# A state space scan on tiles of 4 states x 32 channels, scanned in place in PSUM, inside a fused attention, feed-forward and Mamba kernel

## Chip, cores and metric

One core of one Trainium2 chip runs the whole program in one launch. The metric is the device time of that launch in microseconds (us); each version was run three times and its median is used. All data is fp32. TensorE, VectorE, ScalarE, GpSimd and the DMA issuer SyncE run their own instruction lists and meet at semaphores. In rows of the profile they are called PE (PEld for its weight loads), DVE, ACT, POOL and SP.

## What is computed

x has 2 batches x 1024 steps x 256 channels. Four blocks follow, each with a layer norm before it and a residual after it: a gated delta-rule attention with 16 heads, a feed-forward block (256 to 1024 to 256, silu gate), a Mamba block with 512 inner channels and 16 states, and the feed-forward block again. The change touches only the Mamba block:

```python
xn = rmsnorm(x) * norm_w;  x_inner, z = split(xn @ in_proj.T)
u  = silu(causal_conv4(x_inner) + conv_b)              # 512 channels
x_ssm = u @ x_proj.T                                   # 16 B, 16 C, 1 dt per step
dt = softplus(x_ssm[..., -1:] * dt_w + dt_b)           # 512 channels
h  = exp(dt * A) * h + (dt * u) * B                    # per channel and state, along time
y  = sum over the 16 states of (h * C)  +  D * u
out = (y * silu(z)) @ out_proj.T + residual
```

## The kernel before

Channels lie on the 128 partitions, time along the free dimension. Time is cut in segments of 512, so Mamba is worked in 4 units u (2 segments x 2 batches). After the attention, which is not touched, `all_over` waits for all engines. Then every engine runs a `tail_...` function, in which `tail_drive` merges streams of steps by hand-written times: `scan(u)` (64 items, item i at 100(u+1) + 100 i/64), `front(u)` (norm, projections, convolution, x product and dt of unit u, 44 steps at the places `FRONT_AT[u]`), `ffn(w)` (26 steps at `FFN_AT`), and `close`. The places are only an order: within one engine, a step with a lower number is issued first. `EARLY_AT` places the first feed-forward tile inside the attention. There are 8 feed-forward tiles, 4 before Mamba and 4 after it; most run between scan items.

One scan item is one state of one tile of 128 channels (512 = 4 tiles, 16 states: 64 items per unit). Its steps:

- `decay` (L1900, ScalarE, exp at L1909): exp(dt*A) into one of three PSUM banks; it runs two items ahead and waits for `h_set` of the scan three items back, which frees the bank.
- `feed` (L2004, GpSimd, L2011): dBu = dtu * B for a pair of items (128x1024), two pairs ahead; it waits for `hc_set`, the C product of three pairs back.
- VectorE `scan` (L1691): `tensor_tensor_scan` reads the bank and dBu and writes h to an SBUF tile `hs` (L1705), one 128x512 instruction an item. After each pair one 128x1024 product hc = hs * C (L1712), with both inputs in SBUF.
- `carry_out` (L1915, L1919, ScalarE): in units 0 and 1 the last column of h is kept for the next segment, one small copy a pair.
- `gather` (L1519, TensorE): hc times the identity `eye`, accumulated into a y bank, 2 products of 128x512 a pair (L1522).
- `gate` (L1678, L1684, VectorE): y * silu(z), 4 products a unit; `out_product` and `add_out` (L1530, L1689) follow in the next unit's items 3 to 6.
- SyncE `fetch` (L2058): each state's B and C rows are broadcast from DRAM over 128 partitions, one 256 KB load each, 64 loads a unit, with 4 buffers each.

In `front`, dt comes from `dt_row`, a row of x_ssm that goes out to DRAM and returns broadcast (L2049, L2051); ScalarE makes softplus in two halves of two channel tiles (L1883 to L1895), VectorE ends it (L1674), GpSimd multiplies by u (`dtu`, L1995).

Of the kernel before, what the change touches and what calls it, by code (L numbers as in the profile page):

```python
# [6 lines left out]
F32 = mybir.dt.float32  # L7
# [5 lines left out]
P = 128  # L13
# [74 lines left out]
    [3192.7, 3192.7, 3251.8, 3277.3, 3307.7, 3310.7, 3310.7, 3310.7, 3310.7, 3310.7, 3324.4, 3324.4, 3326.1,  # L88
     3342.2, 3345.1, 3345.1, 3350.8, 3361.7, 3390, 3403.3, 3403.3, 3403.3, 3589.5, 3592.5, 3610.3, 3746.8],
# [4 lines left out]
class Tally:  # L94
# [8 lines left out]
    def after(self, units):  # L103

        return Tally(self.sem, self.per, self.before + self.per * units)
# [53 lines left out]
def hybrid_block(nc, a, out):  # L159
    ctx = ExitStack()  # L160
    with ctx:
# [133 lines left out]
        rk_set, rq_set = tally("rk_set"), tally("rq_set")  # L295
# [8 lines left out]
        kR_turned, kRT_set = tally("kR_turned", 2), tally("kRT_set", 2)  # L304
# [3 lines left out]
        pred_full, d_set = tally("pred_full", NC), tally("d_set", NC)  # L308
        outer_full, within_full, s_set = tally("outer_full", NC), tally("within_full", 2), tally("s_set", NC)
# [4 lines left out]
        wo_full, x_added = tally("wo_full", 4), tally("x_added", 4)  # L314
# [976 lines left out]
        DEEP = 4  # L1291
        AHEAD, LEAD, BACK = 3, 2, 2
# [3 lines left out]
        HALF = ITEMS // 2  # L1296
        DT2 = DT // 2
        PAIRS = ITEMS // DT2
        HALF_P = PAIRS // 2
# [12 lines left out]
        m_A = sm("m_A", [P, DT, NS])  # L1312
# [7 lines left out]
        dtv = [sm(f"dtv{i}", [P, DT, SEG]) for i in range(2)]  # L1320
        dtu = [sm(f"dtu{i}", [P, DT, SEG]) for i in range(2)]
        diag_d = sm("diag_d", [P, DT, P])
        carry = sm("carry", [P, NB, ITEMS])
        Bn = [sm(f"Bn{i}", [P, SEG]) for i in range(DEEP)]
        Cn = [sm(f"Cn{i}", [P, SEG]) for i in range(DEEP)]
        dBu = [sm(f"dBu{i}", [P, DT2, SEG]) for i in range(AHEAD)]
        hs = [sm(f"hs{i}", [P, DT2, SEG]) for i in range(BACK)]
# [26 lines left out]
        b_in = [tally(f"B{i}_in") for i in range(DEEP)]  # L1354
        c_in = [tally(f"C{i}_in") for i in range(DEEP)]
        dA_set, dBu_set, h_set = tally("dA_set"), tally("dBu_set"), tally("h_set")
        hc_set, gathered, carry_set = tally("hc_set"), tally("gathered"), tally("carry_set", PAIRS)
        y_gated, out_full, m_added = tally("y_gated", DT2), tally("out_full", KT), tally("m_added", KT)
# [11 lines left out]
        def item_of(i):  # L1370

            half, r = divmod(i, HALF)
            return half, r // DT2, half * DT2 + r % DT2, r % DT2

        def row_loaded(sems, k):

            return sems[k % DEEP].sem, 16 * (k // DEEP + 1)

# [73 lines left out]
        def tail_tensor(pe):  # L1452
# [10 lines left out]
            def front(u):  # L1463
                cols = columns(ORDER[u])
                if u == 0:
                    pe.wait_ge(mamba_loaded.sem, 10 * 16)
# [52 lines left out]
            def gather(u, p):  # L1519
                pe.wait_ge(*hc_set.at(u * PAIRS + p))  # L1520
                for jj in range(DT2):
                    m = pe.matmul(psum[Y_BANKS[jj]][:, :], eye[:, :], hc[(u * PAIRS + p) % BACK][:, jj, :], start=False,  # L1522
                                  stop=p % HALF_P == HALF_P - 1, skip_group_check=True)
                m.then_inc(gathered.sem)

            def out_product(u, k):
                bank = take()
                pe.wait_ge(*y_gated.at(2 * u + 1, DT2 - 1))
                for j in range(DT):
                    m = pe.matmul(psum[bank][:, :], w_o[:, j, k * P:(k + 1) * P], zs[u % 2][:, j, :], start=j == 0,  # L1530
                                  stop=j == DT - 1)
                m.then_inc(out_full.sem)
                held[bank] = m_added.at(u, k)

            def scan(u):
                for i in range(ITEMS):
                    half, r = divmod(i, HALF)
                    q = 2 * u + half
                    if r == 0:
                        if q:  # L1540
                            gather((q - 1) // 2, PAIRS - 1 if half == 0 else HALF_P - 1)
                    elif r == DT2:
                        if q == 0:
                            pe.wait_ge(*diag_ready.at(0))
                        else:
                            pe.wait_ge(*y_gated.at(q - 1, DT2 - 1))
                        for jj in range(DT2):
                            pe.matmul(psum[Y_BANKS[jj]][:, :], diag_d[:, half * DT2 + jj, :],
                                      xc[u % 2][:, half * DT2 + jj, :], start=True, stop=False, skip_group_check=True)
                        gather(u, i // DT2 - 1)  # L1550
                    elif r % DT2 == 0:
                        gather(u, i // DT2 - 1)
                    if u and i in (3, 5):
                        out_product(u - 1, i // 2 - 1)
                    yield

            def close():
                gather(UNITS - 1, PAIRS - 1)
# [47 lines left out]
        def tail_vector(dve):  # L1606
            ring = Turn(RING)
            dve.wait_ge(mamba_loaded.sem, 10 * 16)
            dve.wait_ge(*mA_exp.at(0))
            dve.tensor_scalar(m_A[:, :, :], m_A[:, :, :], -1.0, None, MUL).then_inc(mA_ready.sem)  # L1610
# [4 lines left out]
            def front(u):  # L1615
# [5 lines left out]
                if u:  # L1621
                    dve.wait_ge(*x_kept.at(u - 1))
                    dve.wait_ge(*dt_set.at(u - 1, DT2 - 1))
# [45 lines left out]
                for p in range(DT2):  # L1669
                    for _ in range(3):  # L1670
                        yield
                    pair_ = slice(p * DT2, (p + 1) * DT2)
                    dve.wait_ge(*dt_log.at(u, p))
                    dve.tensor_tensor(dtv[s][:, pair_, :], dtv[s][:, pair_, :], soft[:, :, :], ADD).then_inc(dt_set.sem)  # L1674
# [3 lines left out]
            def gate(q):  # L1678
                u, half = divmod(q, 2)
                dve.wait_ge(*gathered.at(u * PAIRS + half * HALF_P + HALF_P - 1))  # L1680
                dve.wait_ge(*z_set.at(u))
                for jj in range(DT2):
                    t = zs[u % 2][:, half * DT2 + jj, :]
                    dve.tensor_tensor(t, psum[Y_BANKS[jj]][:, :], t, MUL).then_inc(y_gated.sem)  # L1684
# [6 lines left out]
            def scan(u):  # L1691
                seg, b = divmod(u, NB)
                for i in range(ITEMS):
                    half, r = divmod(i, HALF)
# [3 lines left out]
                    if jj == 0:  # L1698
                        dve.wait_ge(*dBu_set.at(p))
                        if seg:  # L1700
                            if i == 0:
                                dve.wait_ge(*carry_set.at(b, PAIRS - 1))
                        elif p >= BACK:
                            dve.wait_ge(*carry_set.at(0, p - BACK))
# [9 lines left out]
                    if r == 1 and 2 * u + half:  # L1714
                        gate(2 * u + half - 1)
# [6 lines left out]
            def close():  # L1722
                yield
                gate(2 * UNITS - 1)
# [62 lines left out]
        def tail_scalar(act):  # L1787
            ring = Turn(RING)
            act.preload_act_table_set(LN_EXP)
            act.wait_ge(mamba_loaded.sem, 10 * 16)  # L1790
            act.activation(m_A[:, :, :], m_A[:, :, :], ACT.Exp).then_inc(mA_exp.sem)

            def front(u):
# [30 lines left out]
                def seed(j, bank):  # L1824
# [8 lines left out]
                    if j == 0 and u >= 2:  # L1833
                        act.wait_ge(*gathered.at((u - 1) * PAIRS - 1))
# [40 lines left out]
                for p in range(DT2):  # L1875
# [3 lines left out]
                    else:  # L1879
                        act.wait_ge(*dt_set.at(u, p - 1))  # L1880
# [294 lines left out]
```

## Time and profile before

| | |
|---|---|
| median of 3 runs | 2618.57 us (2617.99 to 2619.5) |
| the profiled execution | 2619.83 us, its span 2618.0 us |
| busy: PE, DVE, ACT, POOL | 93%, 81%, 54%, 49% of the span |
| clock of TensorE over the span | 0.983 of 2.4 GHz |
| attention and first feed-forward tile | 0 to 1832 us |
| before the first scan | 1832 to 1942.2 us |
| four scan units | 1942.2 to 2538.6 us |
| after the last unit | 2538.6 to 2618.0 us |

A row of the lines view gives the source line, engine, operation, output<-inputs, shapes and count, then the summed busy time and the mean of one, then the idle time of the engine just before them and what ended it. A fp32 product on TensorE is two records in these views.

### The profile page before, as it was taken

The page shows a single profiled execution, that of the slowest core. Times are in us where ns is not written, and L with a number is a line of the kernel's source. Part 1 is how long each engine was busy: PE and PEld are TensorE (multiplying, and loading weights), DVE is VectorE, ACT ScalarE, POOL GpSimd, SP SyncE. Part 2 cuts the span into 40 slices and gives each one's busy share as a digit, 9 for nine tenths or more (in the row PEclk, how much of TensorE's full clock was granted, in tenths as well). Part 3 has the DMA queues.
Part 4 walks back from the last instruction along what each step waited for, and adds up shares of the span by engine and source line. Part 5 has one row for each costly group of instructions (what it writes and reads, how often), then busy time and mean ns, then how long its engine had stood idle before and what let it go on. Part 6 is the DMA issues. An engine that isn't in the chain of part 4 may idle for free.

```text
span 2618.0 us, 102732 instructions
## 1 busy us (share of the span) xinstructions
PE 2441.7 (93%) x46512; PEld 1462.9 (56%) x46512; DVE 2122.1 (81%) x3249; ACT 1408.8 (54%) x2647; POOL 1273.1 (49%) x989
## 2 busy tenths in 40 slices
PE   6799999999999999999999999989899898998989
PEld 3466666666666666666666666664333333333333
DVE  3778888888989888989899888863349999999981
ACT  3555555555655565566566655542465646455332
POOL 0556555555555555655555555540035645545530
PEclk8899999999999999999999999999999999999999
DMA  1000000000000000000000000010023323333320
GB/s 55 23 10 14 14 23 14 13 14 14 24 14 14 14 24 14 14 14 24 13 14 17 21 14 14 7 58 1 26 74 99 130 92 126 106 105 121 129 85 16
DMA packets 52069, 105.61 MB, mean 40 GB/s; under 512 B 7084, under 2 KB 11948, under 8 KB 51376
## 3 DMA queue, kind: packets, MB, share of 16 engines
q1 hardware_dynamic: 51632, 99.04, 11.5%
q8 instruction: 365, 5.98, 1.0%
q14 instruction: 72, 0.59, 0.1%
HBM read 96.65 MB, written 2.37 MB: 38 GB/s over the span
## 4 chain that ended last, share of the span: by engine, by line
PE 77%; DVE 11%; issue 6%; ACT 4%; POOL 1%; DMA 0%; SPq 0%; DVEq 0%; ACTq 0%
PE bank L381 13%; PE bank L483 7%; DVE hs L1705 6%; PE bank L446 5%; PE bank L631 4%; PE bank L1522 4%; PE pair L599 4%; PE pair L589 3%; PE bank L571 3%; PE bank L605 2%; PE bank L544 2%; PE bank L553 2%; PE bank L415 2%; PE pair L1444 2%; PE bank L594 2%
## 5 line engine op out<-in xcount | busy, mean ns | idle before, releaser
L673 DVE SCALAR_TENSOR_TENSOR cv<-raw,taps,cv 128x1024 f32<-128x1024 f32 x288 | 407.0, 1422 | 16.0 <-ACT cv L939 14.7
L2011 POOL TENSOR_TENSOR dBu<-dtu,Bn 128x1024 f32<-128x1024 f32 x128 | 306.1, 2393 | 229.5 <-DVE hc L1712 224.6
L381 PE MATMUL bank<-xn,W 128*128 128x512 f32 x768 | 378.3, 616 | 0.0
L938 ACT ACTIVATE raw<-bank 128x512 f32<-128x512 f32 x192 | 114.7, 598 | 401.3 <-PE bank L381 400.3
L1522 PE MATMUL bank<-hc,eye 128*128 128x512 f32 x512 | 255.1, 627 | 56.7 <-DVE hc L1712 56.6
L1909 ACT ACTIVATE bank<-dtv,m_A 128x512 f32<-128x512 f32 x256 | 174.4, 687 | 210.1 <-DVE hs L1705 209.4
L1198 POOL TENSOR_TENSOR kL<-kL,tot 128x512 f32<-128x512 f32 x128 | 199.8, 1561 | 163.3 <-PE bank L446 162.2
L381 PEld LDWEIGHTS bank<-xn,W 128*128 128x128 f32 x768 | 137.4, 192 | 135.1 <-issue 131.2
L1522 PEld LDWEIGHTS bank<-hc,eye 128*128 128x128 f32 x512 | 93.9, 195 | 206.6 <-DVE hc L1712 116.8
L1712 DVE TENSOR_TENSOR hc<-hs,Cn 128x1024 f32<-128x1024 f32 x128 | 172.8, 1350 | 7.9 <-PE bank L1522 3.7
L1200 POOL TENSOR_TENSOR R<-R,tot 128x512 f32<-128x512 f32 x128 | 165.3, 1291 | 0.0
L1705 DVE TENSOR_TENSOR_SCAN hs<-bank,carry,dBu 128x512 f32<-128x512 f32 x128 | 158.3, 1269 | 1.9 <-ACT bank L1909 1.9
L1705 DVE TENSOR_TENSOR_SCAN hs<-bank,dBu 128x512 f32<-128x512 f32 x128 | 150.8, 1206 | 2.3 <-ACT bank L1909 1.5
L446 PE MATMUL bank<-R,kL 128*32 128x64 f32 (+1 forms) x10240 | 135.0, 204 | 14.9 <-POOL R L1200 8.0
L631 PE MATMUL bank<-WT,WO 128*128 128x512 f32 x256 | 140.1, 631 | 0.3 <-ACT WT L1112 0.3
L446 PEld LDWEIGHTS bank<-R,kL 128*32 128x32 f32 x10240 | 115.3, 111 | 39.9 <-issue 19.7
L1216 POOL TENSOR_TENSOR kL<-kL,tot 128x512 f32<-128x512 f32 x32 | 33.8, 1057 | 211.1 <-PE bank L471 211.1
L599 PE MATMUL pair<-vT,kT 64*128 64x128 f32 x1024 | 126.7, 323 | 6.6 <-DVE vT L849 6.5
L939 ACT ACTIVATE cv<-bank,taps 128x512 f32<-128x512 f32 x192 | 130.9, 682 | 0.0
L759 DVE TENSOR_TENSOR R<-R,tot 128x512 f32<-128x512 f32 x128 | 107.6, 841 | 26.4 <-PE bank L446 25.2
L1173 POOL TENSOR_TENSOR R<-qn,gate 128x1024 f32<-128x1024 f32 x32 | 77.4, 2418 | 102.2 <-ACT gate L999 102.2
L1179 POOL TENSOR_TENSOR bm<-masks,bs 128x1536 f32<-128x1536 f32 x32 | 101.1, 3160 | 47.6 <-DVE bs L695 47.4
(267 smaller groups left out, 5579.2 us busy)
## 6 DMA issues: line engine op xcount, KB each, us to landing
Bn<-ssm_rows SPq DMA_DIRECT2D x128, 256.0 KB, 3.5
Cn<-ssm_rows SPq DMA_DIRECT2D x128, 256.0 KB, 3.2
W<-in_head_w SPq DMA_DIRECT2D x32, 448.0 KB, 3.4
WO<-in_out_w SPq DMA_DIRECT2D x32, 192.0 KB, 2.4
xT<-in_xT SPq DMA_DIRECT2D x1, 2048.0 KB, 8.0
out_xT<-xT SPq DMA_DIRECT2D x4, 512.0 KB, 3.7
xn<-in_w_gate SPq DMA_DIRECT2D x1, 1024.0 KB, 6.5
xn<-in_w_up SPq DMA_DIRECT2D x1, 1024.0 KB, 8.3
```

The costliest lines, as they stand in the source:

```text
L381: m = pe.matmul(psum[bank][:, :], w[:, (kind * KT + k) * P:(kind * KT + k + 1) * P], xn[:, k, b, cols], start=k == 0, stop=k == KT - 1)
L446: m = pe.matmul(o, block(kL[s], c, b, u), r)
L483: m = pe.matmul(psum[INV][quad(w), c * SUBB:(c + 1) * SUBB], lhsT[quad(w), c, :], rhs[quad(w), c, :])
L599: m = pe.matmul(psum[CHAIN[b]][:, P:2 * P], kT[s][rows_of(b), c, :], vT[g % 3][rows_of(b), c, :])
L631: pe.matmul(psum[bank][:, :], WO[s][:, (k + 1) * P:(k + 2) * P], WT[s][:, 4 * hh:4 * hh + 4, :].rearrange("p c n -> p (c n)")).then_inc(wo ...
L673: dve.scalar_tensor_tensor(cv[m % 2][:, :, :], raw[m % 2][:, :, i:i + SEG], taps[:, h, KQV[n], i:i + 1], cv[m % 2][:, :, :], MUL, ADD).the ...
L1198: pool.tensor_tensor(Lv[:, :, 0, :], Lv[:, :, 0, :], spread(two[:, :, 1], 2, half), MUL).then_inc(up_l.sem)
L1522: m = pe.matmul(psum[Y_BANKS[jj]][:, :], eye[:, :], hc[(u * PAIRS + p) % BACK][:, jj, :], start=False, stop=p % HALF_P == HALF_P - 1, skip ...
L1705: dve.tensor_tensor_scan(hs[p % BACK][:, jj, :], psum[A_BANKS[at % NA]][:, :], dBu[p % AHEAD][:, jj, :], carry[:, b, i:i + 1] if seg else ...
L1712: dve.tensor_tensor(hc[p % BACK][:, :, :], hs[p % BACK][:, :, :], spread(Cn[p % DEEP][:, :], 1, DT2), MUL).then_inc(hc_set.sem)
L1909: act.activation(psum[A_BANKS[at % NA]][:, :], dtv[u % 2][:, j, :], ACT.Exp, scale=m_A[:, j, n:n + 1]).then_inc(dA_set.sem)
L2011: pool.tensor_tensor(dBu[at % AHEAD][:, :, :], dtu[s][:, half * DT2:(half + 1) * DT2, :], spread(Bn[at % DEEP][:, :], 1, DT2), MUL).then_i ...
```

## The change

The tile of one scan item becomes 4 states x 32 channels: partition 32s + c holds state s and channel c of a group of 32. An item is (j, sg, q): channel tile j of 128, group sg of four states, group q of 32 channels in the tile. There are 64 items a unit as before.

- Every state's rows of B and C are loaded once a unit, each over 32 partitions (8 loads of 64 KB per sg).
- dt and dt*u must be replicated: each half is stored to a DRAM tensor `wide` and read back as `dt_wide` and `dtu_wide` (4 loads of 256 KB each per channel tile, two buffers). `dtv` and `dtu` shrink to one half each; `dtu` shares memory with `mu` and `soft`.
- The scan writes h over exp(dt*A) in the PSUM bank. hc is now two 128x512 products a pair, PSUM times C, instead of one 128x1024; the banks are freed by `hc_set` and no longer by `h_set`.
- `carry_out` runs before each `decay` and waits for `hc_set`; in units 0 and 1 it copies one column an item from PSUM.
- `gather` sums four states and four items at once: four products with `sel` (128x32), each into its own 32 partitions of one y bank, after each 4 items.
- `feed` waits for `h_set` of three pairs back. `gate` is one product a channel tile.
- `FRONT_AT` and `EARLY_AT` have new numbers; `FFN_AT` has not. Some semaphores of the attention are used again in the tail.

```diff
-    [-197.6, -140.5, -120.7, -58.3, ... 18, ... 32.9, ... 55.5, 55.5, 58.4, ... 83.8],      # FRONT_AT[0]
+    [-204.5, -204.5, -195.4, -186.8, ... -65.6, ... -54.3, 10.8, ... 14.2, ... 48.5, ... 84.6],
...
-            def gather(u, p):
-                pe.wait_ge(*hc_set.at(u * PAIRS + p))
-                for jj in range(DT2):
-                    m = pe.matmul(psum[Y_BANKS[jj]][:, :], eye[:, :], hc[(u * PAIRS + p) % BACK][:, jj, :], start=False,
-                                  stop=p % HALF_P == HALF_P - 1, skip_group_check=True)
+            def gather(n, sg):
+                group = n * SG + sg
+                pe.wait_ge(*hc_set.at(2 * group + 1, DT2 - 1))
+                for q in range(QS):
+                    m = pe.matmul(psum[Y_BANKS[n % 2]][quad(q), :], sel[:, :],
+                                  hc[(2 * group + q // DT2) % BACK][:, q % DT2, :], start=False, stop=sg == SG - 1,
+                                  skip_group_check=True)
                 m.then_inc(gathered.sem)
...
-                    dve.tensor_tensor_scan(hs[p % BACK][:, jj, :], psum[A_BANKS[at % NA]][:, :], dBu[p % AHEAD][:, jj, :],
+                    h = psum[A_BANKS[at % NA]]
+                    dve.tensor_tensor_scan(h[:, :], h[:, :], dBu[p % AHEAD][:, jj, :],
                                            carry[:, b, i:i + 1] if seg else 0.0, MUL, ADD).then_inc(h_set.sem)
                     if jj == DT2 - 1:
-                        dve.wait_ge(*h_set.at(at))
-                        dve.wait_ge(*row_loaded(c_in, p))
+                        dve.wait_ge(*rows_loaded(c_in, u, sg))
                         if p >= BACK:
-                            dve.wait_ge(*gathered.at(p - BACK))
-                        dve.tensor_tensor(hc[p % BACK][:, :, :], hs[p % BACK][:, :, :], spread(Cn[p % DEEP][:, :], 1, DT2),
-                                          MUL).then_inc(hc_set.sem)
+                            dve.wait_ge(*gathered.at((p - BACK) // 2))
+                        for k in range(DT2):
+                            dve.wait_ge(*h_set.at(p * DT2 + k))
+                            dve.tensor_tensor(hc[p % BACK][:, k, :], psum[A_BANKS[(p * DT2 + k) % NA]][:, :],
+                                              Cn[sg][:, :], MUL).then_inc(hc_set.sem)
...
+            def carry_out(at):
+                act.wait_ge(*hc_set.at(at // DT2, at % DT2))
+                if seg == 0:
+                    act.activation(carry[:, b, i:i + 1], psum[A_BANKS[at % NA]][:, SEG - 1:SEG],
+                                   ACT.Copy).then_inc(carry_set.sem)
+                    act.wait_ge(*carry_set.at(u, i))
...
                 if at >= NA:
-                    act.wait_ge(*h_set.at(at - NA))
-                act.activation(psum[A_BANKS[at % NA]][:, :], dtv[u % 2][:, j, :], ACT.Exp,
-                               scale=m_A[:, j, n:n + 1]).then_inc(dA_set.sem)
+                    carry_out(at - NA)
+                act.activation(psum[A_BANKS[at % NA]][:, :], dt_wide[n % 2][:, q, :], ACT.Exp,
+                               scale=m_A[:, i:i + 1]).then_inc(dA_set.sem)
...
+                wide(0)
+                for sg in range(SG):
+                    rows(sg)
+                wide(1)
```

In SyncE's front each half's dt is stored after `dt_set` and its dt*u after `dtu_set`. `rows(sg)` issues 4 loads of B and 4 of C; `wide(j)` issues 4 of dt and 4 of dt*u for channel tile j; `wide(2)` and `wide(3)` are issued while tiles 1 and 2 are scanned.

## Rows read from the trace of the kernel before

**Rows 1.** Windows: busy us (count) of PE, PEld, DVE, ACT, POOL; clock; DMA.
```profile
1832.00:1942.20 110.20, 95.51 (x215) 40.38 (x216) 30.15 (x42) 60.26 (x75) 15.53 (x14) 0.95 0.13 40
1942.20:2402.30 460.10, 406.22 (x898) 165.21 (x896) 441.04 (x391) 263.21 (x417) 252.89 (x120) 0.98 0.34 111
2402.30:2538.60 136.30, 124.41 (x269) 50.65 (x268) 130.15 (x118) 56.03 (x79) 70.51 (x30) 0.96 0.36 118
2538.60:2618.04 79.44, 71.44 (x165) 30.83 (x164) 15.74 (x22) 14.89 (x18) 0.00 (x0) 1.00 0.04 13
```

**Rows 2.** Waits of DVE in the scan units: total us, times, longest us.
```profile
DVE xT L1689 <- PE pair L1530: 5.4, 4, 1.8
DVE hc L1712 <- PE bank L1522: 3.7, 4, 1.4
DVE hs L1705 <- ACT bank L1909: 3.4, 5, 1.3
```

**Rows 3.** Lines of DVE in the scan units, 1942 to 2539 us.
```profile
L1712 DVE TENSOR_TENSOR hc<-hs,Cn 128x1024 f32<-128x1024 f32 x128 | 172.8, 1350 | 7.9 <-PE bank L1522 3.7
L1705 DVE TENSOR_TENSOR_SCAN hs<-bank,carry,dBu 128x512 f32<-128x512 f32 x128 | 158.3, 1269 | 1.9 <-ACT bank L1909 1.9
L1705 DVE TENSOR_TENSOR_SCAN hs<-bank,dBu 128x512 f32<-128x512 f32 x128 | 150.8, 1206 | 2.3 <-ACT bank L1909 1.5 <-ACT carry L1919 0.8
L1649 DVE SCALAR_TENSOR_TENSOR xc<-mraw,m_taps,xc 128x512 f32<-128x512 f32 x36 | 28.7, 810 | 1.6 <-POOL mraw L1974 0.4
L1581 DVE TENSOR_TENSOR sq<-f_cen_t,f_rstd 128x1024 f32<-128x1024 f32 x4 | 11.4, 2857 | 2.9 <-ACT f_rstd L1756 2.9
L1684 DVE TENSOR_TENSOR zs<-bank,zs 128x512 f32<-128x512 f32 x14 | 9.0, 681 | 0.2 <-PE bank L1522 0.2
```

**Rows 4.** Timeline of DVE in unit 0: start us, duration us, instruction.
```profile
2066.03 3.34 DVE L1712 TENSOR_TENSOR hc<-hs,Cn 128x1024 f32<-128x1024 f32 x1
2069.29 2.32 DVE L1705 TENSOR_TENSOR_SCAN hs<-bank,dBu 128x512 f32<-128x512 f32 x2
2071.65 1.30 DVE L1712 TENSOR_TENSOR hc<-hs,Cn 128x1024 f32<-128x1024 f32 x1
2072.87 2.32 DVE L1705 TENSOR_TENSOR_SCAN hs<-bank,dBu 128x512 f32<-128x512 f32 x2
```

**Rows 5.** Timeline of POOL beside it.
```profile
2062.62 5.66 POOL L2011 TENSOR_TENSOR dBu<-dtu,Bn 128x1024 f32<-128x1024 f32 x2
```

**Rows 6.** Timeline of DVE: two PSUM-fed products in a row, and what follows.
```profile
2094.80 1.28 DVE L1684 TENSOR_TENSOR zs<-bank,zs 128x512 f32<-128x512 f32 x2
2096.00 1.27 DVE L1593 TENSOR_TENSOR raw<-raw,pair 128x512 f32<-128x512 f32 x2
```

**Rows 7.** Timeline of DVE: one pair in unit 3.
```profile
2498.42 2.45 DVE L1705 TENSOR_TENSOR_SCAN hs<-bank,carry,dBu 128x512 f32<-128x512 f32 x2
...
2502.05 1.28 DVE L1705 TENSOR_TENSOR_SCAN hs<-bank,carry,dBu 128x512 f32<-128x512 f32 x1
```

**Rows 8.** Lines of PE in the scan units.
```profile
L1522 PE MATMUL bank<-hc,eye 128*128 128x512 f32 x509 | 253.8, 627 | 56.7 <-DVE hc L1712 56.6
```

**Rows 9.** Lines of PE from 900 to 1000 us, in the attention.
```profile
L446 PE MATMUL bank<-R,kL 128*32 128x64 f32 x128 | 2.2, 220 | 0.0
```

**Rows 10.** Lines of ACT in the scan units.
```profile
L1909 ACT ACTIVATE bank<-dtv,m_A 128x512 f32<-128x512 f32 x256 | 174.4, 687 | 210.1 <-DVE hs L1705 209.4
L1919 ACT ACTIVATE carry<-hs 128x2 f32<-128x2 f32 x64 | 12.2, 190 | 9.7 <-DVE hs L1705 9.7
```

**Rows 11.** Timeline of ACT: a silu with its two table loads; the last instruction before the scans.
```profile
1940.17 1.28 ACT L1776 ACT_TABLE_LOAD   x1
...
2076.55 1.28 ACT L1771 ACT_TABLE_LOAD   x1
...
2081.76 1.28 ACT L1776 ACT_TABLE_LOAD   x1
```

**Rows 12.** DMA issues: count, KB each, median us to landing.
```profile
xT<-in_xT SPq DMA_DIRECT2D x1, 2048.0 KB, 8.0
```

More of the change, by code:

```diff
@@ L101, in at, with after @@
         return self.sem, self.before + self.per * unit + k + 1
-    def after(self, units):
-        return Tally(self.sem, self.per, self.before + self.per * units)
+    def after(self, units, per=None):
+        return Tally(self.sem, per or self.per, self.before + self.per * units)
 def spread(ap, axis, n):
@@ L1319, in hybrid_block @@
         xs, dt_row, soft = un[0:NX, 0, :], un[:, 1, :], mu
-        dtv = [sm(f"dtv{i}", [P, DT, SEG]) for i in range(2)]
-        dtu = [sm(f"dtu{i}", [P, DT, SEG]) for i in range(2)]
+        dtv = sm("dtv", [P, DT2, SEG])
+        dtu = mu
+        dt_wide = [sm(f"dt_wide{i}", [P, QS, SEG]) for i in range(2)]
+        dtu_wide = [sm(f"dtu_wide{i}", [P, QS, SEG]) for i in range(2)]
         diag_d = sm("diag_d", [P, DT, P])
         carry = sm("carry", [P, NB, ITEMS])
-        Bn = [sm(f"Bn{i}", [P, SEG]) for i in range(DEEP)]
-        Cn = [sm(f"Cn{i}", [P, SEG]) for i in range(DEEP)]
+        Bn = [sm(f"Bn{i}", [P, SEG]) for i in range(SG)]
+        Cn = [sm(f"Cn{i}", [P, SEG]) for i in range(SG)]
         dBu = [sm(f"dBu{i}", [P, DT2, SEG]) for i in range(AHEAD)]
-        hs = [sm(f"hs{i}", [P, DT2, SEG]) for i in range(BACK)]
         hc = [sm(f"hc{i}", [P, DT2, SEG]) for i in range(BACK)]
@@ L1353, in hybrid_block @@
         dt_set, dtu_set = tally("dt_set", DT2), tally("dtu_set", DT2)
[L1354 to L1358, printed above, removed]
+        dt_stored, dtu_stored = tally("dt_stored"), tally("dtu_stored")
+        b_in = [tally(f"B{i}_in") for i in range(SG)]
+        c_in = [tally(f"C{i}_in") for i in range(SG)]
+        dt_wide_in = [tally(f"dt_wide{i}_in") for i in range(2)]
+        dtu_wide_in = [tally(f"dtu_wide{i}_in") for i in range(2)]
+        dA_set, dBu_set, h_set = kRT_set.after(NG, 1), rq_set.after(NG, 1), d_set.after(NG, 1)
+        hc_set, gathered, carry_set = s_set.after(NG, DT2), pred_full.after(NG, 1), tally("carry_set", ITEMS)
+        y_gated, out_full, m_added = x_added.after(NG, DT), tally("out_full", KT), tally("m_added", KT)
         def columns(n):
@@ L1536, in scan @@
                 for i in range(ITEMS):
[L1537 to L1552, printed above, removed]
+                    j, sg, q = item_of(i)
+                    n = u * DT + j
+                    if q == 0 and sg == 0 and n:
+                        gather(n - 1, SG - 1)
+                    elif q == 0 and sg:
+                        if sg == 1:
+                            if n < 2:
+                                pe.wait_ge(*diag_ready.at(0))
+                            else:
+                                pe.wait_ge(*y_gated.at(0, n - 2))
+                            pe.matmul(psum[Y_BANKS[n % 2]][:, :], diag_d[:, j, :], xc[u % 2][:, j, :], start=True,
+                                      stop=False, skip_group_check=True)
+                        gather(n, sg - 1)
                     if u and i in (3, 5):
@@ L1723, in close @@
                 yield
-                gate(2 * UNITS - 1)
+                gate(UNITS * DT - 1)
                 yield
@@ new lines, in scan, with rows, wide @@
+            def scan(u):
+                def rows(sg):
+                    last = (u - 1) * PAIRS + (DT - 1) * JP + sg * DT2 + DT2 - 1
+                    for t, sems, first, free in ((Bn, b_in, 0, dBu_set.at(last)), (Cn, c_in, NS, hc_set.at(last, DT2 - 1))):
+                        if u:
+                            sp.wait_ge(*free)
+                        for n in range(QS):
+                            row = first + sg * QS + n
+                            sp.dma_start(t[sg][quad(n), :],
+                                         a["scratch"][u, row:row + 1, :].broadcast_to([SUBB, SEG])).then_inc(sems[sg].sem, 16)
+                def wide(j):
+                    n = u * DT + j
+                    stored = 16 * (u * DT2 + j // DT2 + 1)
+                    for k, (t, sems, kept) in enumerate(((dt_wide, dt_wide_in, dt_stored), (dtu_wide, dtu_wide_in, dtu_stored))):
+                        if n >= 2:
+                            sp.wait_ge(*(dBu_set.at((n - 1) * JP - 1) if k else dA_set.at((n - 1) * JI - 1)))
+                        sp.wait_ge(kept.sem, stored)
+                        for q in range(QS):
+                            sp.dma_start(t[n % 2][quad(q), :, :],
+                                         a["wide"][u, k, j * P:(j + 1) * P, :].rearrange("(q c) t -> c q t", c=SUBB)).then_inc(
+                                             sems[n % 2].sem, 16)
+                wide(0)
+                for sg in range(SG):
+                    rows(sg)
+                wide(1)
```

182 lines of the change are left out of this document (85 added, 97 removed), and 24 rows, old and new, of the table FRONT_AT.

## The prediction

> **What bounds the kernel now.** I read the windows by stage first [rows 1]. The four scan units last 596.4 us (460.1 + 136.3). VectorE is busy for 571.2 us of them (441.04 + 130.15) and TensorE for 530.6 us. So VectorE sets this stage, with only 25.2 us idle. TensorE comes second at 89%, ScalarE (319 us) and GpSimd (323 us) are far behind. Before the scans (110 us) and after them (79 us) it is the other way round: TensorE is busy for 95.5 and 71.4 us, VectorE for 30 and 16 us. The attention isn't touched. So the change is worth what it does to VectorE's 596 us, plus what it does to the start of the first scan.
>
> Second, the waits of VectorE in this stage [rows 2]. About 9.1 us are waits for TensorE and only 3.4 us for ScalarE's exp. ScalarE is hidden now, with a reserve that the change touches.
>
> Third, the lines of VectorE [rows 3], and there the mean against the shortest. 128 products hc take 1350 ns on average. In the timeline the clean one starts 1.22 us before the next instruction (2071.65 to 2072.87), while another takes 3.34 us [rows 4]. That one begins at 2066.03 and ends at 2069.37, which is 1.1 us after GpSimd ended its second dBu at 2068.28 [rows 5]. It stood until GpSimd was done. That dBu suffered as well: two take 5.66 us. The feed-forward scaling (L1581) shows the same with 2857 ns. The products that read PSUM, L1684, have a mean of 681 ns [rows 3] and I found none that stretched. So a VectorE product with both inputs in SBUF collides with GpSimd, and one fed from PSUM doesn't.
>
> **The change part by part**, against the profiled execution (2619.8 us, 1.3 us above the median).
>
> (a) hc from PSUM. The collisions go. They are 172.8 us less 128 x 1.225 us (a free one) = **-16.0 us**.
>
> (b) The clean pair. Now it takes 3.58 us in units 0 and 1 (2069.29 to 2072.87) [rows 4] and 3.63 us in units 2 and 3 [rows 7]. It is two scans, a wait of hc for the scan right before it, and hc. After the change the first product waits for the first scan, which is long done, and the second one for a scan that ended during the first. Two PSUM-fed products with what follows take 1.20 us (2094.80 to 2096.00) [rows 6]. Two scans start to start take 2 x 1.13 us (2.32 less the last one's 1.19) [rows 4] and 2 x 1.19 us with a carry [rows 7]. So a pair is 3.46 and 3.57 us. 64 x 0.12 + 64 x 0.06 = **-11.5 us**. No row shows a scan that writes PSUM. Its two cycles an element leave room, and exp writes the same bank at 687 ns for 512 elements [rows 10]; ScalarE's pace is no evidence for VectorE's, so I bound it by 0 and by 0.1 us an instruction (256 x 0.1 = 26 us) and take 0.
>
> The rule that speaks against this is in the Trainium skill, VectorE: DVE Perf Modes, section on the TRN2 errata: a VectorE instruction costs 58 fixed cycles from SBUF and 120 from PSUM. By it two short products (2 x 632 cycles) take 1.32 us where one long one takes 1.13 us, and as an estimate from that page term (b) would lose some 24 us more. The trace's 0.60 us a product doesn't agree.
>
> (c) Other VectorE instructions with two SBUF inputs still meet GpSimd. L1581 loses 4 x (2.857 - 1.225) = 6.5 us, L1649 36 x (0.810 - 0.752) = 2.1 us, some others 2.6 us: 11 us. Today dBu starts when hc ends, so whatever follows hc meets all of it. It will start when the pair's scans end, and half of it passes beside the two products. Between 0 and -11 us, I take half, **-5 us**.
>
> (d) The sums on TensorE. 256 products (two records each) before and after, but each is now 32 columns wide and goes to its own partitions. In the attention such records, 64 columns long and turning over four groups, cost 2.2 us / 128 = 17 ns each [rows 9]. Full-width ones cost 253.8 / 509 = 499 ns for 512 columns [rows 8], 62 ns for 64. So the four run beside one another, 3.6 times as fast, and TensorE loses some 180 us of work. That pays only where VectorE waits for it, 11.7 us in this stage with the small rows (9.1 of them in rows 2). Between 0 and -12 us; what is left are waits in chains with ScalarE, so **-8 us**.
>
> (e) ScalarE. This is the price. Exp for item i+3 was released by scan i, and is now released by the product after it. In the worst place one scan (1.13 us) and one product (0.60 us) now come first, so ScalarE's reserve falls by 1.73 us. In quiet stretches the rest suffices: exp and carry copy take 0.69 + 0.19 us [rows 10] while VectorE has a product and a scan, 1.73 us, to do. It doesn't where ScalarE does something long. A silu with its table loads takes 6.5 us (2076.55 to 2083.04) [rows 11]. There are 7 of them in the stage (4 feed-forward, 3 fronts), and 6 softplus halves of about 5 us. VectorE now hides them almost wholly, since front and feed-forward work lies there too. I charge 7 x 1.73 + 6 x 1.0 = **+18 us**. Bounds: 0 if the new places hide them, and +42 if each silu shows all that exceeds VectorE's 4.6 us in hand (8.5 - 4.6 = 3.9 us, seven times) and each softplus half 2.5 us. The carry copies double to 128, 12 us more on a ScalarE that is 57% busy there; they are in this.
>
> (f) The first scan. It follows ScalarE's last table load (1940.17) [rows 11], which follows all gate products of the second feed-forward tile on TensorE. The new places put front(0) ahead of the first tile's up products, so the same TensorE work stands before the scan. The added chain (two stores, 8 loads of replicated tiles, 8 of B and C) is hidden behind the 24 us of products that were moved after it, if 2 MB come in about 8 us as x does [rows 12]. But convolution and silu now hold up TensorE's three ring banks. **+3 us**, between -5 and +15.
>
> (g) Later units: `wide` and `rows` are issued a tile (28 us) ahead, total traffic falls (64 loads of 256 KB a unit become 32, and 32 small ones), SyncE waits for nothing that is late. dt, dtu, gates: same count. `EARLY_AT` reorders work inside a full TensorE. After the scans nothing changes. 0, within 3 us.
>
> Sum: -16.0 - 11.5 - 5 - 8 + 18 + 3 = **-19.5 us**, or 2600.3 us for the profiled execution and **2599 us** as a median.
>
> **The rivals.**
>
> 1. The places do their work, (e) falls to about 3 us and VectorE's waits for TensorE vanish: -16 - 11.5 - 8 - 12 + 3 + 0 = -44, 2574 us. For it: front was moved, and TensorE gets a third of its stage back. Against: `FFN_AT`, where four of the silus lie, is as before.
>
> 2. Slower: ScalarE paces the scans. It decides from 46 us of stalls on. Place: exp of the odd items, released a product late. Price: 42 us of (e), no gain in (c) and (d), and (f) at +12: -16 - 11.5 + 42 + 12 = +26, 2645 us; with half of (c) and (d) about 2635 us. For it: a reserve of 1.73 us against 6.5 us blocks. Against: only 3.4 us of waits for exp today.
>
> 3. No change: a short PSUM-fed product costs its whole 0.68 us, not 0.60. 0.16 x 128 = +20 us, which takes back the sum: 2619 us. The estimate from the page above gives 2623 us. Against it stands [rows 6]. A slower scan into PSUM ends in the same place.
>
> 4. The replicated tiles come late, at the start of unit 0 and at tile borders. 48 loads are issued in a row before unit 0, and they also queue ahead of one another. 15 us at the start and 1 us at each of 15 borders in place of +3: 2626 us. Against: borders are 28 us apart.
>
> 5. The four 32-column products don't overlap. Then (d) is 0 and TensorE stays at 89%: 2607 us.
>
> **How the numbers follow.** 2599 us (own range 2585 to 2612): 0.42. Rival 1: 0.20. Rival 5: 0.06. Rival 3: 0.10. Rival 2: 0.15. Rival 4: 0.07. A change of 0.2% (5.2 us) is about what a measurement of this kernel tells from none. Faster by more holds the forecast and rivals 1 and 5, 0.68; within 0.2% is rival 3, and the nearer half of rival 4 makes it 0.12; slower has the rest, 0.20. The range 2568 to 2634 leaves out the lowest end of rival 1 and the worse half of rival 2.
>
> **What would show it.** Right: hc rows of about 680 ns without any above 0.75 us; a pair of 3.46 us; 32-column records four at a time; waits of VectorE for exp at 15 to 25 us, next to silu blocks. Wrong: scan rows above 1.25 us without a carry (in-place costs), waits for exp above 40 us (rival 2), VectorE or GpSimd waiting for DMA into `dt_wide` or `dtu_wide` (rival 4), a first scan later than 1957 us, or an attention that ends elsewhere than 1832 us.

## The result and the profile after

The changed kernel takes 2615.5 us (median of 20 runs, 2608.85 to 2622.1), the kernel before 2619.28 us beside it (20 runs). The ratio is 0.9982, with an interval of 0.9974 to 0.999: 0.18% or some 4 us faster. The forecast was 19.5 us. The kernels of the experiments were run in two sessions, with the kernel before beside them at 2622.08 us (experiments 1 to 4) and 2623.61 us (5 to 8), so they are compared by their ratios to it. The profiled execution took 2615.51 us with a span of 2613.7 us, 4.3 us less than the span before.

The windows by stage come first, in the columns of [rows 1]. The four units stand in one row here. They were two rows before, 596.4 us together.

```profile
1832.00:1945.90 113.90, 98.77 (x215) 40.78 (x214) 29.89 (x41) 61.46 (x76) 13.87 (x14) 0.94 0.24 71
1945.90:2534.20 588.30, 429.07 (x1167) 145.44 (x1169) 542.54 (x637) 326.54 (x559) 320.98 (x151) 0.85 0.32 79
2534.20:2613.70 79.50, 72.08 (x168) 30.80 (x168) 14.98 (x21) 14.89 (x18) 0.00 (x0) 0.97 0.04 13
```

VectorE's busy time in the units fell from 571.2 to 542.5 us, by 28.7. The units got only 8.1 us shorter, because VectorE's idle time in them (row length less busy time) rose from 25.2 to 45.8 us, by 20.6. The first scan starts 3.7 us later (1942.2 to 1945.9), and the tail is as long as before. -28.7 + 20.6 + 3.7 + 0.1 is the -4.3 us of the span.

Idle time is of two kinds. Waits above 0.15 us, which the waits view lists, rose from 19.5 to 44.9 us. The short gaps below that fell from 5.7 to 0.9 us. Most of them stood between the second scan of a pair and the product that needed its result. Now the product that follows needs the first scan only.

Where the idle time is, the waits of VectorE in the units show (against [rows 2]):

```profile
DVE bank L1716 <- ACT bank L1931: 15.0, 10, 2.5
DVE sq L1596 <- ACT f_rstd L1768: 11.7, 4, 3.0
DVE raw L1608 <- ACT vc L1786: 7.1, 4, 2.3
DVE vc L1608 <- PE pair L1449: 5.6, 2, 3.9
```

The first three wait for ScalarE: exp, the feed-forward's 1/deviation, its silu. They were 3.4, 2.9 and 0 us. All waits for ScalarE together rose from 8.2 to 37.1 us (1.1 us of them lie just ahead of the first scan, 0.7 before the change). Most waits for exp stand right behind a silu, of the feed-forward or of a front. The waits for TensorE in this stage fell from 11.7 to 6.8 us, and the fourth line is most of what is left.

The lines of VectorE in the units (against [rows 3]):

```profile
L1724 DVE TENSOR_TENSOR hc<-bank,Cn 128x512 f32<-128x512 f32 x256 | 161.9, 672 | 0.0
L1716 DVE TENSOR_TENSOR_SCAN bank<-bank,carry,dBu 128x512 f32<-128x512 f32 x128 | 158.5, 1273 | 6.1 <-ACT bank L1931 4.1 <-issue 2.0
L1716 DVE TENSOR_TENSOR_SCAN bank<-bank,dBu 128x512 f32<-128x512 f32 x128 | 151.6, 1214 | 10.9 <-ACT bank L1931 10.9
L1596 DVE TENSOR_TENSOR sq<-f_cen_t,f_rstd 128x1024 f32<-128x1024 f32 x4 | 4.9, 1225 | 11.7 <-ACT f_rstd L1768 11.7
```

The product reads PSUM and no record of it exceeds 692 ns: it collides no more. The scan that writes PSUM takes 1214 and 1273 ns, as it took 1206 and 1269 ns into SBUF. The feed-forward scaling is at its free duration (1225 ns for 2857), but the wait ahead of it grew by more than it saved. The clean pair in VectorE's timeline (against [rows 4]; start, duration):

```profile
2054.77 2.33 DVE L1716 TENSOR_TENSOR_SCAN bank<-bank,dBu 128x512 f32<-128x512 f32 x2
2057.02 1.26 DVE L1724 TENSOR_TENSOR hc<-bank,Cn 128x512 f32<-128x512 f32 x2
2058.20 2.33 DVE L1716 TENSOR_TENSOR_SCAN bank<-bank,dBu 128x512 f32<-128x512 f32 x2
```

From 2054.77 to 2058.20 is 3.43 us a pair, where 3.46 was forecast and 3.58 was the pair of [rows 4]. And TensorE's sums, one group of four in its timeline (eight records):

```profile
2054.91 1.06 PE L1539 MATMUL bank<-hc,sel 128*32 128x512 f32 x8 [0.92 <-DVE hc L1724]
```

### The profile page after: what moved, and what is told of

It is laid out like the page before. It is cut to its first block, busy times and chain, and to the rows that moved or that the text cites. A ratio compares the mean times of both kernels' runs of the same rounds, so it can differ in the third digit from the quotient of the medians.

```text
span 2613.7 us, 102996 instructions
## 1 busy us (share of the span) xinstructions
PE 2343.5 (90%) x46512; PEld 1391.4 (53%) x46512; DVE 2089.5 (80%) x3377; ACT 1417.7 (54%) x2711; POOL 1266.8 (48%) x989
## 4 chain that ended last, share of the span: by engine, by line
PE 70%; DVE 14%; issue 9%; ACT 6%; DMA 1%; POOL 1%; SPq 0%; ACTq 0%; DVEq 0%; POOLq 0%
PE bank L381 13%; PE bank L483 7%; DVE bank L1716 6%; PE bank L446 5%; PE bank L631 4%; PE pair L599 4%; PE pair L589 3%; DVE hc L1724 3%; PE bank L571 3%; PE bank L605 2%; PE bank L553 2%; PE bank L544 2%; PE bank L415 2%; PE bank L594 2%; PE bank L399 1%
## 5 line engine op out<-in xcount | busy, mean ns | idle before, releaser
L2016 POOL TENSOR_TENSOR dBu<-dtu_wide,Bn 128x1024 f32<-128x1024 f32 x128 | 301.2, 2358 | 221.0 <-DVE bank L1716 194.1
L1931 ACT ACTIVATE bank<-dt_wide,m_A 128x512 f32<-128x512 f32 x256 | 173.3, 688 | 142.6 <-DVE hc L1724 138.3
L1539 PE MATMUL bank<-hc,sel 128*32 128x512 f32 x512 | 84.7, 740 | 113.9 <-DVE hc L1724 113.8
L1716 DVE TENSOR_TENSOR_SCAN bank<-bank,carry,dBu 128x512 f32<-128x512 f32 x128 | 158.5, 1273 | 6.1 <-ACT bank L1931 4.1
L1724 DVE TENSOR_TENSOR hc<-bank,Cn 128x512 f32<-128x512 f32 x256 | 161.9, 672 | 0.0
L1716 DVE TENSOR_TENSOR_SCAN bank<-bank,dBu 128x512 f32<-128x512 f32 x128 | 151.6, 1214 | 10.9 <-ACT bank L1931 10.9
L446 PE MATMUL bank<-R,kL 128*32 128x64 f32 (+1 forms) x10240 | 135.2, 205 | 13.7 <-POOL R L1200 7.2
L849 DVE TENSOR_TENSOR vT<-vT,pair 128x128 f32<-128x128 f32 x256 | 71.7, 280 | 68.3 <-PE pair L589 67.8
```

The source lines that it names most:

```text
L446: m = pe.matmul(o, block(kL[s], c, b, u), r)
L1716: dve.tensor_tensor_scan(h[:, :], h[:, :], dBu[p % AHEAD][:, jj, :], carry[:, b, i:i + 1] if seg else 0.0, MUL, ADD).then_inc(h_set.sem)
L1724: dve.tensor_tensor(hc[p % BACK][:, k, :], psum[A_BANKS[(p * DT2 + k) % NA]][:, :], Cn[sg][:, :], MUL).then_inc(hc_set.sem)
L1931: act.activation(psum[A_BANKS[at % NA]][:, :], dt_wide[n % 2][:, q, :], ACT.Exp, scale=m_A[:, i:i + 1]).then_inc(dA_set.sem)
L2016: pool.tensor_tensor(dBu[at % AHEAD][:, :, :], dtu_wide[n % 2][:, half * DT2:(half + 1) * DT2, :], spread(Bn[sg][:, :], 1, DT2), MUL).then ...
```

## The experiments

Theory R: VectorE's new idle time is ScalarE's lost reserve, since exp is released by the C product, 1.2 to 1.7 us later than by the scan. The rivals were C (the fall of TensorE's granted clock, 0.98 to 0.85, holds VectorE up) and P (the new places of the steps hold it up).

**1. The late release alone, in the kernel before.** Each exp waits for the pair's C product; nothing else is changed.

```diff
-                    act.wait_ge(*h_set.at(at - NA))
+                    act.wait_ge(*hc_set.at((at - NA) // DT2))
```

> The kernel before, with one wait changed: decay waits for hc_set of the pair that used the bank, in place of h_set of the scan. Nothing else of the change is in it. Theory R (the late release on ScalarE gives the gain back): VectorE's waits for exp, f_rstd and silu results in the scan units go from about 6 us to 25-35 us and the time to 2635-2645 us. The reserve falls more than in the changed kernel, since one 1.2 us product frees both banks. Theory C (the freed TensorE runs at half clock and is late): the release does little, within 5 us of 2619 us, clock about 0.98.

Measured: 2661.91 us, 1.0138 of before (1.0118 to 1.0158). The waits of VectorE:

```profile
DVE sq L1581 <- ACT f_rstd L1756: 13.7, 4, 3.4
DVE hc L1712 <- PE bank L1522: 12.9, 7, 6.3
DVE hs L1705 <- ACT bank L1909: 10.4, 9, 2.6
...
DVE hs L1705 <- ACT carry L1919: 6.3, 3, 3.2
```

The release alone costs 1.4%, some 36 us, where the whole change gains 4. Its largest item is the one that the forecast left out: the scaling `sq` waits 13.7 us for `f_rstd`, where it waited 2.9. Nobody touched `f_rstd`; it stands on ScalarE's list behind an exp that now waits. The price is above R's range of 2635 to 2645 us, for two reasons. VectorE's waits for ScalarE are 45.0 us in all, not 25 to 35; here one long product frees both banks, so the release is later than in the changed kernel, and the size can't be carried over. And the old kernel has a nearly full TensorE: with everything later, the waits for it rise from 11.7 to 24.3 us, those of hc alone from 3.7 to 12.9.

**2. A fourth bank for exp, in the changed kernel.** One y bank instead of two pays for it. Exp still runs two items ahead.

```diff
-        Y_BANKS, A_BANKS, RING = (0, 1), (2, 3, 4), (5, 6, 7)
+        Y_BANKS, A_BANKS, RING = (0,), (1, 2, 3, 4), (5, 6, 7)
...
```

> The changed kernel with four PSUM banks for exp and one for y (two and three before in the change: y 2, exp 3); exp runs two items ahead as before, so the product it waits for lies one item further back. Theory R: VectorE's waits for ScalarE in the scan units fall from about 36 us to under 12 us, the stage from 588 us to 562-570 us, the time to 2590-2598 us. Theory C: clock stays at 0.85 in the stage, the waits for f_rstd stay at 3 us each, time within 4 us of 2615.5 us. A single y bank could add waits of TensorE for the gates, at most 15 x 1 us, which VectorE needn't feel.

Measured: 2599.45 us, 0.9911 of before (0.9897 to 0.9926), the fastest of all. The window of the units, then VectorE's waits in them:

```profile
1950.30:2520.90 570.60, 422.09 (x1167) 144.15 (x1169) 546.27 (x637) 325.55 (x559) 322.32 (x151) 0.87 0.34 82
...
DVE bank L1716 <- ACT bank L1931: 12.4, 9, 3.5
DVE vc L1608 <- PE pair L1449: 4.0, 2, 2.6
DVE raw L1608 <- ACT vc L1786: 2.1, 2, 1.5
...
DVE sq L1596 <- ACT f_rstd L1768: 0.6, 1, 0.6
```

VectorE idles 24.3 us in the units, for 45.8. Exp waits hardly less (12.4 for 15.0), and ScalarE's waits are 15.8 us in all, where under 12 were expected; stage and time end just above their ranges. What went away is what stood behind exp: 11.7 became 0.6, 7.1 became 2.1. Some 4 us of that came back as busy time, as three of the four scalings now meet GpSimd again and take 2.5 us.

How that comes about, ScalarE's timeline at one feed-forward tile shows. First the changed kernel:

```profile
2020.69 0.69 ACT L1931 ACTIVATE bank<-dt_wide,m_A 128x512 f32<-128x512 f32 x1
2023.70 0.17 ACT L1918 ACTIVATE carry<-bank 128x1 f32<-128x1 f32 x1 [2.32 <-DVE hc L1724]
2023.91 0.69 ACT L1931 ACTIVATE bank<-dt_wide,m_A 128x512 f32<-128x512 f32 x1
2024.62 1.28 ACT L1762 ACT_TABLE_LOAD   x1
2025.91 0.69 ACT L1766 ACTIVATE f_rstd<-bank,biases 128x512 f32<-128x512 f32 x1
```

After the exp at 2020.69 it stands 2.32 us for the product that frees a bank (VectorE's products start at 2023.00). Only then come the carry copy, the exp, the table load and the `f_rstd` for which VectorE waits 3.03 us:

```profile
2023.00 1.27 DVE L1724 TENSOR_TENSOR hc<-bank,Cn 128x512 f32<-128x512 f32 x2
...
2027.29 1.23 DVE L1596 TENSOR_TENSOR sq<-f_cen_t,f_rstd 128x1024 f32<-128x1024 f32 x1 [3.03 <-ACT f_rstd L1768]
```

With four banks the last exp ahead of the same table load needs no such wait. ScalarE's timeline of that kernel, and the scaling on VectorE:

```profile
2022.00 0.69 ACT L1931 ACTIVATE bank<-dt_wide,m_A 128x512 f32<-128x512 f32 x1
2022.71 1.28 ACT L1762 ACT_TABLE_LOAD   x1
...
2025.38 1.24 DVE L1596 TENSOR_TENSOR sq<-f_cen_t,f_rstd 128x1024 f32<-128x1024 f32 x1 [0.63 <-ACT f_rstd L1768]
```

**3. The old places in the changed kernel.** `FRONT_AT` and `EARLY_AT` as before the change.

```diff
-    [-204.5, -204.5, -195.4, -186.8, ...      # FRONT_AT, EARLY_AT of the change
+    [-197.6, -140.5, -120.7, -58.3, ...       # those of before
```

> The changed kernel with FRONT_AT and EARLY_AT of the kernel before. Theory R: the places hardly matter in the scan stage; the first scan is later, since dt's way through DRAM is no longer hidden behind moved products: 8-20 us, 2623-2635 us in all. Rival P (the new places cause the waits of VectorE): waits for ScalarE fall under 15 us and the time under 2612 us.

Measured: 2652.49 us, 1.0118 of before (1.0101 to 1.0136). The waits of VectorE:

```profile
DVE bank L1716 <- ACT bank L1931: 27.4, 12, 5.8
DVE sq L1596 <- ACT f_rstd L1768: 11.7, 4, 3.0
DVE bank L1716 <- POOL dBu L2016: 9.7, 2, 6.1
DVE bank L1716 <- issue: 5.7, 1, 5.7
DVE cen L1639 <- DMA ssm_wide<-cen: 5.6, 1, 5.6
```

P falls, and R's own estimate (8 to 20 us, hardly any of it in the units) was too low: the new places are worth 1.4% to this kernel (1.0118 to 0.9982), and without them the change would lose 1.2%. With the old ones exp comes later (27.4 us for 15.0), and two waits of the kind of rival 4 appear: 9.7 us for a late dBu, 6.1 of them ahead of the first scan, and 5.6 us for a transfer. The waits of GpSimd say what dBu was late for:

```profile
POOL dBu L2016 <- DVE bank L1716: 194.0, 96, 5.6
POOL dBu L2016 <- DMA Bn<-ssm_rows: 35.0, 3, 13.3
```

It stands 35.0 us for the rows of B, which the changed kernel waits 13.4 us for, and never for `dtu_wide`. So dBu is late by the rows that come from x_ssm, not by the replicated tiles. The way of dt through DRAM has a part of its own: VectorE's 5.6 us are a wait until dt*u is stored, and ScalarE stands 11.5 us for the same stores, which free the buffer of the next softplus. The wait for `f_rstd` is 11.7 us in both: it lies at the feed-forward tiles, whose places `FFN_AT` the change left alone.

**4. The sums full width.** Each of the four products has 128 columns, three quarters of them zeros, so that TensorE is as loaded as before.

```diff
-                    m = pe.matmul(psum[Y_BANKS[n % 2]][quad(q), :], sel[:, :],
+                    m = pe.matmul(psum[Y_BANKS[n % 2]][:, :], sel[:, q * P:(q + 1) * P],
...
```

> The changed kernel with each of the four sums as a full 128x128 product (sel with 32 used columns and 96 zero columns, into the whole y bank): the same sums, but one after another. Theory R: TensorE gets back about 170 us of work and its clock about 0.97; VectorE's waits for TensorE rise from 7 us by 5-15 us, those for ScalarE stay at about 36 us: 2618-2630 us. Theory C: with the full clock back, the waits for f_rstd and silu results fall by 10 us or more and the time to 2605-2612 us.

Measured: 2645.86 us, 1.0085 of before (1.0071 to 1.0098). Window of the units, then the waits of VectorE:

```profile
1948.90:2562.20 613.30, 532.94 (x1163) 221.02 (x1162) 544.42 (x637) 326.49 (x559) 320.91 (x151) 0.96 0.31 76
...
DVE bank L1716 <- ACT bank L1931: 13.0, 10, 2.5
DVE sq L1596 <- ACT f_rstd L1768: 11.7, 4, 3.0
DVE hc L1724 <- PE bank L1539: 11.3, 4, 3.3
DVE zs L1697 <- PE bank L1539: 10.4, 12, 2.6
```

The granted clock is back at 0.96 and the waits for ScalarE are nearly what they were (13.0 and 11.7 us; the one of `vc` for TensorE is 4.7 us, 5.6 at 0.85): C falls. And it prices the packed sums. Without them the time is 1.0% worse than with them (1.0085 to 0.9982). VectorE's waits for TensorE, all lines of the view together, are 33.9 us against 6.8. Those for ScalarE are 4 us less, and that makes the 23 us by which its idle time (68.9 us) exceeds that of the changed kernel. R expected a rise of 5 to 15 us and 2618 to 2630 us; both came out higher. The kernel before had only 11.7 us of them with the same load on TensorE.

**5. The scan into SBUF.** h is written over dBu in SBUF, the C products read it there, and the scan alone releases exp. GpSimd waits for product and carry copy.

```diff
-                    dve.tensor_tensor_scan(h[:, :], h[:, :], dBu[p % AHEAD][:, jj, :],
+                    dve.tensor_tensor_scan(dBu[p % AHEAD][:, jj, :], h[:, :], dBu[p % AHEAD][:, jj, :],
...
-                act.wait_ge(*hc_set.at(at // DT2, at % DT2))
+                act.wait_ge(*h_set.at(at))
...
```

> The changed kernel with the scan written back into dBu in SBUF and not into the PSUM bank; hc (still two 128x512 products a pair) reads dBu, exp is released by h_set again, feed by hc_set and the carry copy. It undoes the scan in place in PSUM alone, and keeps the tile shape, replicated dt and the selection sums. Theory R: VectorE's waits for ScalarE in the scan units fall from 36 to under 12 us, and the collisions with GpSimd come back on hc, VectorE busy 555-570 us against 542.5: the stage takes 572-582 us against 588, the time 2600-2610 us. If the collisions are worth more than the late release, the time is above 2616 us.

Measured: 2640.96 us, 1.0066 of before (1.0044 to 1.0088). The window of the units and the product's line:

```profile
1957.00:2572.70 615.70, 430.47 (x1167) 147.77 (x1169) 593.37 (x637) 335.56 (x559) 328.19 (x151) 0.85 0.31 76
...
L1724 DVE TENSOR_TENSOR hc<-dBu,Cn 128x512 f32<-128x512 f32 x256 | 201.8, 827 | 2.4 <-PE bank L1539 2.4
```

The early release does what R says: VectorE's idle time is 22.3 us for 45.8, and its waits for exp, `f_rstd` and silu are 5.0, 2.8 and 0.6 us. But its busy time is 593.4 us, 51 above the changed kernel's, where 555 to 570 us were expected. 40 us of the 51 lie in these products. 50 of the 256 take more than 780 ns, up to 2831 ns. Timeline of both engines at one of them:

```profile
2067.24 3.55 DVE L1724 TENSOR_TENSOR hc<-dBu,Cn 128x512 f32<-128x512 f32 x2
2067.45 2.79 POOL L2018 TENSOR_TENSOR dBu<-dtu_wide,Bn 128x1024 f32<-128x1024 f32 x1
```

Two products take 3.55 us for 1.26 while one dBu runs. So the collisions are there again, and in this kernel they outweigh the early release, the case for which a time above 2616 us was expected. Their 51 us can't be set beside the 16 of term (a): GpSimd is released at other moments here than in either kernel. The Trainium skill, SBUF — State Buffer, section "Who interferes with whom", says that a VectorE instruction with two SBUF inputs contends with a GpSimd instruction that reads SBUF, and that one with at most one SBUF input, outside the 2-port modes, doesn't. The rows agree, with 50 of 256 products above 780 ns against none of 256.

**6. Four banks, exp three items ahead.** As 2, with exp issued one item earlier, so that it again waits for the newest release.

```diff
-                    if i + 2 < ITEMS:
-                        decay(u, i + 2)
+                    if i + 3 < ITEMS:
+                        decay(u, i + 3)
...
```

> Four exp banks and one y bank as in e2, and exp issued three items ahead in place of two. The product that an exp waits for is then again the one of the item before, as in the changed kernel, but one more finished exp lies ready when a silu block begins. Theory R says that two things cost: too few exps in hand ahead of a silu block, and f_rstd queued behind an exp that waits. This keeps the second and mends the first: waits for exp under 6 us (12.4 in e2), waits for f_rstd and silu results back to 10-19 us (2.7 in e2): about 2598-2606 us. If only the number of exps in hand counts, it is faster than e2, 2592 us.

Measured: 2607.57 us, 0.9938 of before (0.9925 to 0.9952). The waits of VectorE:

```profile
DVE sq L1596 <- ACT f_rstd L1768: 11.9, 4, 3.1
DVE raw L1608 <- ACT vc L1786: 7.0, 4, 2.3
...
DVE bank L1716 <- ACT bank L1931: 1.1, 1, 1.1
```

This takes the two costs apart. The fourth bank can be spent on exp's own lateness (15.0 to 1.1 us, but 11.9 and 7.0 stay) or on what is queued behind it (0.6 and 2.1, but 12.4 stays). The second is worth more, 0.9911 against 0.9938, and the sum of these three waits says the same: 15.1 against 20.0 us. The waits came out as expected, the time 1.6 us above its range.

**7. Without the carry copies.** This kernel leaves out handing the state from the first segment to the second; the scans of the second start from zeros, read in the same way.

```diff
-                if seg == 0:
-                    act.activation(carry[:, b, i:i + 1], psum[A_BANKS[at % NA]][:, SEG - 1:SEG],
-                                   ACT.Copy).then_inc(carry_set.sem)
-                    act.wait_ge(*carry_set.at(u, i))
...
```

> The changed kernel without the 128 carry copies of ScalarE (left out: the state handed from the first time segment to the second; those scans start from a tensor of zeros, at the same cost). Theory R: the copies are short and hidden, only those in front of an exp that is late count: 0.2 us in each of some 12 stalls of units 0 and 1, 2-6 us less than 2615.5. If the copies were the cause, units 0 and 1 would fall by 12 us or more to the level of unit 2 without its carry.

Measured: 2609.32 us, 0.9945 of before (0.9928 to 0.9961). The waits of VectorE:

```profile
DVE sq L1596 <- ACT f_rstd L1767: 11.3, 4, 2.8
DVE bank L1715 <- ACT bank L1926: 11.1, 8, 1.7
DVE raw L1608 <- ACT vc L1785: 6.2, 4, 1.9
```

The copies, 128 instead of 64 and now ahead of each exp, cost 0.4% by the ratio (0.9945 to 0.9982, some 10 us, and by the intervals anything from 5 to 14), or 5.8 us by the length of the units in the two profiles (588.3 to 582.5). 2 to 6 us were expected. Some 4 us of the 5.8 are exp's waits (15.0 to 11.1). Units 0 and 1, the only ones with copies, got 6.8 us shorter together. So the copies are a small part of the 37 us of waits for ScalarE (31.3 without them), and the waits at the feed-forward tiles stay without them.

**8. One y bank, three exp banks.** The control for 2 and 6.

```diff
-        Y_BANKS, A_BANKS, RING = (0, 1), (2, 3, 4), (5, 6, 7)
+        Y_BANKS, A_BANKS, RING = (0,), (2, 3, 4), (5, 6, 7)
...
```

> The changed kernel with one y bank in place of two, exp on three banks as in the change: the control of e2. Theory R: within 3 us of 2615.5 us, waits for ScalarE as in the change (36 us). If the single y bank did something by itself, it shows here.

Measured: 2616.64 us, 0.9974 of before (0.9959 to 0.9989), as the changed kernel; VectorE's waits are 13.4, 11.7 and 7.1 us. The second y bank gives nothing that can be told from noise, and the gain of 2 is the fourth exp bank's.

## Why the prediction was wrong

The direction and the mechanism of each gain were right, the size was not: 4 us for 19.5. The wide range (2568 to 2634) held the time, the forecast's own (2585 to 2612) did not, and a change within 0.2% had been given a chance of 0.12. Term by term, from the two profiles (waits inside the units; what lies ahead of the first scan is in (f)):

| term | forecast | measured |
|---|---|---|
| (a) + (b) scans and products, start to start | -27.5 | -26.2 |
| (c) other collisions | -5 | -7.3 |
| (d) waits for TensorE | -8 | -4.9 |
| (e) waits for ScalarE | +18 | +28.5 |
| (f) start of the first scan | +3 | +3.7 |
| other waits and tail | 0 | about +2 |

**The step that failed is (e).** 10.5 of the 15 us that are missing are here. It asked only when exp would come too late for the scan. There it charged 18 us and +11.6 was measured (3.4 to 15.0 us), beside the long ScalarE blocks as forecast. What it left out is the other side of a longer wait. ScalarE issues in order, so an exp that waits 1.2 to 1.7 us more delays `f_rstd` and silu behind it, for which VectorE waits too: +8.8 us before the scaling, +7.1 us for the silu, +1.5 us for dt. The working named the change's new wait, but not what is queued behind the waiting instruction. Experiment 1 shows it in the kernel before, 2 and 6 show each half removed by itself. The row for it stood in [rows 3]: L1581 waits 2.9 us for `f_rstd`, four times, so VectorE was already waiting there, and a further delay of ScalarE would show.

**(a) and (b) came out within 1.3 us, in part by luck.** From each instruction's start to the next one's, less the waits above 0.15 us, the scans took 312.0 us before and 296.7 us after, the products 163.3 and 152.4 us. (b) took 3.58 us for a clean pair without a carry, but the product in it was slightly stretched (1.30 us as a record). A pair in which it isn't, with 1.23 us, takes 3.50 us:

```profile
2019.80 2.33 DVE L1705 TENSOR_TENSOR_SCAN hs<-bank,dBu 128x512 f32<-128x512 f32 x2
2022.15 1.23 DVE L1712 TENSOR_TENSOR hc<-hs,Cn 128x1024 f32<-128x1024 f32 x1
2023.30 2.33 DVE L1705 TENSOR_TENSOR_SCAN hs<-bank,dBu 128x512 f32<-128x512 f32 x2
```

The stretch was counted in (a) already, so (a) and (b) together promised some 5 us too much. The new pair made up for 3 of them: it takes 3.43 and 3.55 us, where 3.46 and 3.57 were forecast. The write to PSUM is free, as was assumed without a row for it.

**(d)** was -4.9 for -8. The wait for the second feed-forward product (`vc`) grew from 1.4 to 5.6 us. The sums were 3.2 times as fast where 3.6 was worked out: 1.06 us a group, against 8 x 0.43 us from start to start with full-width ones, both at the full clock of 2.4 GHz. The overlap estimate came from 64-column records, and that was near enough. Here the Trainium skill, TensorE: Matmul & The Clock Gate, Part 3, on packing small matmuls, has 2.38 times for three tiles of 32 columns over 512; four gave 3.2 here.

**(c) and (f)** held within 2.3 us. (f) is less certain than it looks, as one execution differs from the next: the attention, whose code is the same, ended 1 us earlier in the profile after, and 13 us apart in the seven profiles with the new places. From its end to the first scan it is +4.7 us. (g), forecast as 0, can't be read off by itself. Experiment 3 shows that the new places are worth 1.4%. They could not help with (e)'s second half, which lies at places that weren't moved; rival 1 failed for that reason.

The rivals: 2 names the mechanism that took the gain, but its 46 us of stalls weren't reached. Experiment 1 comes to 45 us of waits for ScalarE and 3 to 54. 3 ended near the measured time for another reason: products start 0.59 us apart, not 0.68. The Trainium skill, VectorE: DVE Perf Modes, section on the TRN2 errata, has 120 fixed cycles from PSUM, so 632 cycles or, as an estimate from it, 0.66 us for this product. That is near the record of one product (672 ns), but not what a further one costs, 0.59 us. 4 did not occur: the copies into `dt_wide` and `dtu_wide` land in 4.6 and 7.2 us, and neither VectorE nor GpSimd waits for them. 5 fell by the group of 1.06 us.

Open: why a full TensorE costs VectorE 33.9 us of waits under the changed order (experiment 4) and cost 11.7 in the kernel before. The banks come free later and the sums start later in both 1 and 4, but no run separates the release of the banks from the grouping of four sums at a time.

## What to carry to other kernels

When an edit lengthens a wait on an engine that isn't the bottleneck, price two things apart: the result of the waiting instruction, and all that is queued behind it on that engine for which the bottleneck already waits. One more buffer removes either, and here it was better spent on shortening the queue (the same distance ahead, an older release) than on running further ahead. Read the clean duration of an instruction from many of them and not from one row: a row that is slightly stretched counts the stretch twice, once in the collisions and once in the clean time. And time a pair from start to start, since busy time leaves out short gaps; here they hid 4.8 us of the gain.

## What the runs showed of the hardware

- A `tensor_tensor_scan` of 128x512 that writes over its input in PSUM takes 1214 ns (1273 with a carry), as one into SBUF (1206, 1269).
- Two 128x512 products fed from SBUF beside a GpSimd product of 128x1024 took 3.55 us for 1.26. In sum VectorE was busy for 593.4 us instead of 542.5, with h in SBUF and not in PSUM and the releases that go with it (experiment 5).
- 128x512 products fed from PSUM have records of 672 ns but start 0.59 us apart; a record overlaps the next one by some 0.08 us.
- TensorE's mean granted clock in the units fell from 0.98 to 0.85 of 2.4 GHz when its busy time there fell from 530.6 to 429.1 us, and stood at 0.96 with 532.9 us of wide sums. At 0.85 VectorE waited 6.8 us for TensorE, at 0.98 in the kernel before 11.7 us.
- Four 32-column products of 512 columns, eight records, took 1.06 us at the full clock.
